# Experts' down product and two gate/up blocks in three f32r passes, with the orders of all engines rewritten (Mamba2 block gated by a mixture of experts)

## The chip, the cores and the metric

One Trainium2 chip, 8 cores, one launch. Each core takes one half (128 tokens) of one of four sequences. The cores do not talk to each other. The metric is the device time of the slowest core, in microseconds.

## The reference

`x` is (4, 256, 256) in float32. What is computed, in short form:

```python
xn = layernorm(x)
# s: a Mamba2 layer and an MLP, each with its residual
xz = rmsnorm(xn) @ in_proj.T              # z 2048, x 2048, B 64, C 64, dt 32
xBC = silu(causal_conv4(xBC) + conv_b)
dt = softplus(dt + dt_bias); dA = exp(-exp(A_log) * dt)
h = dA * h + dt * x_t * B_t;  y = C_t . h + D * x_t     # 32 heads of 64 x 64
y = rmsnorm(y * silu(z)) @ out_proj.T
x1 = xn + y
s = x1 + (silu(g_) * u_) @ mlp_out.T      # g_, u_ = rmsnorm(x1) @ mlp_in.T, 1024 each
# g: 8 experts of width 176, two chosen per token, and a shared one of width 352
h = silu(xn @ wg.T) * (xn @ wu.T)         # all experts, 1760 columns in all
g = silu((h * routing weights) @ wd.T)
out = x + s * g
```

## The kernel before

A core holds its own 128 tokens (OWN) and the 128 ahead of them (PRE), whose conv and state it works out itself. All products run over 128-row tiles with tokens on one side. The scan is written as products with a matrix of decays: `scan` (DVE) makes running sums, `weigh_decays` (POOL) multiplies them with B.C, `carried` and `heads_out` (PE) are the products for the state brought in and for the own tokens.

One function, `build`, holds five bodies (`sync`, `vector`, `scalar`, `gpsimd`, `tensor`), one for each engine. A body first defines its steps as small functions and then calls them one by one: this hand-written list is the order of the engine, and an engine never passes a step that waits. Between engines stand semaphores, and PSUM is handed out by the table `FILL_ORDER`: each fill has a bank, and a step on PE waits until the bank's fill before has been read.

The steps that matter here:

- PE: `project_x(unit)` (units 0, 1 and "bc" in f32 as two-by-two products of 256 columns; units 2 to 7 in three f32r passes, hi.hi, hi.lo, lo.hi), `cumulate` (L1050, running sums of dt.A), `gate_z(q)`, `transpose_x(q)`, `expert_block(b)` (L1081, five blocks of 352 gate and 352 up columns, f32), `match_bc` (B.C), `carried`, `heads_out`, `project_out`, `experts_down` (L1148, 14 tiles, f32, 256 columns), `mlp_in` (f32r passes), `mlp_down`.
- ACT: `high_part_wx` (L772) rounds a unit's weights to f32r, `first_tap` and `silu_conv` are the conv's ends, `softplus_exp`, `softplus_log` (L777, L781) make dt, `decays` (L792) takes the exponentials, `place_bc` (L802), `scale_x`, `gate_silu`, `high_part_mi`.
- POOL: `low_part_wx` (L926) subtracts the rounded part, `add_last_tap`, `weigh_decays`, `add_squares`, `rstd_of_g` (L959, the norm ahead of out_proj), `rstd_of_1`.
- DVE: conv taps, dt between exp and log, `fold_squares` (L539), `residual`, `low_mi` (L562), `mlp_hidden`.
- SP issues the loads of all weights on one queue, in the order of its list; `load_decays` and `load_carried` read back the decay rows that ACT has stored.

The split that units 2 to 7 already have:

```python
def high_part_wx(unit):
    act.wait_ge(loaded_wx[WX_CHUNK_OF[unit]], 16)
    act.activation(wx_hi[:, X_SPLIT.index(unit), :], wx_sb[:, WX_AT[unit]:WX_AT[unit] + WX_SIZE[unit]],
                   ACT.Copy).then_inc(high_wx[unit], 1)
```

POOL then writes `wx_lo = wx_sb - wx_hi`, and PE multiplies three times instead of once. `wx_hi` and `wx_lo` lie over the places of `mi_sb` and `wd_sb`, so the loads of `mi` and `wd` wait on SP until PE has filled x units 2 to 7.

Of the kernel before, what the change touches and what calls it, by code (L numbers as in the profile page):

```python
# [7 lines left out]
F32 = mybir.dt.float32  # L8
# [4 lines left out]
P = 128  # L13
# [44 lines left out]

LAST_TAP_UNITS = (2, 3, 4, 5, 6, 7)
# [18 lines left out]
def build(nc, x, wx, wgu, wz, wd, wo, mi, mo, pack_a_in, pack_b_in, pack_c_in, decay_rows, out):  # L78
    with ExitStack() as ctx:
# [78 lines left out]
        acc = sb("acc", [P, RING, 2, SEQ])  # L158
        acc_bc = sb("acc_bc", [P, SEQ])
        last_tap = sb("last_tap", [P, 2, 2, SEQ])  # L160
        xsT = sb("xsT", [P, CT, SEQ])
# [14 lines left out]
        sg = wx_sb[:, FFALL:FFALL + 2 * BLK].rearrange("p (b n) -> p b n", b=2)  # L176
        gsq = m[:, 0:4, :, :].rearrange("p a b t -> p a (b t)")
        hT = xsT[:, :, 0:P]
# [27 lines left out]
        decays_in = [sem(f"decays_in{n}") for n in range(2)]  # L206
        high_mi = [sem(f"high_mi{n}") for n in range(MBLK)]
        split_mi = [sem(f"split_mi{n}") for n in range(MBLK)]
        stored = sem("stored")
        names = ("xr_high", "xr_split", "warm_ready", "power_ready", "ones_ready", "stats_step", "var_ready", "rstd_ready", "normed",  # L210
# [58 lines left out]
        def _(sp):  # L269
# [82 lines left out]
        def _(dve):  # L352
# [69 lines left out]
            def normalise():  # L422
# [115 lines left out]

            def fold_squares(q):  # L539
# [806 lines left out]
```

## Time and profile before

| what | us |
|---|---|
| three runs | 85.24, 85.10, 84.99 (median 85.1) |
| the profiled execution's own time | 84.66 |
| its span, slowest core (6) | 82.8 |
| spans of the eight cores | 82.0 to 82.8 |
| granted TensorE clock, every core | 1.000 |
| PE, DVE, ACT, POOL busy | 78.1, 57.5, 54.3, 43.7 |
| HBM over the span | 229 GB/s |

The span runs from a core's first to its last instruction. The profiled execution took 1.86 us more than its span, and was 0.44 us shorter than the median of the three runs. In the rows below an engine's line is the line of kernel.py, and `out<-in` the tiles; in a timeline the time in brackets is how long the engine stood idle before, and who released it.

### The profile page before, as it was taken

To read this page: it belongs to the slowest core of one execution; us is meant where nothing else is said; L and a number is where in the kernel's file an instruction comes from. 1 tells how busy PE (TensorE), PEld (TensorE's weight loads), DVE (VectorE), ACT (ScalarE), POOL (GpSimd) and SP (SyncE) were. 2 spreads that over 40 slices of the span, in tenths; PEclk is the share of its full clock that TensorE was granted. 3 is DMA by queue.
4 is the path that set the end of the run, shared out by engine and by line. 5 is a ranking of instruction groups with operands and counts; after the bars stand their busy time and mean duration, and the time that the engine had idled before them with its cause. 6 is when DMAs were issued, how large, how long until landed. Compare 5 with 4: busy or idle time off the path is not lost.

```text
span 82.8 us, 1592 instructions; the slowest of 8 cores (82.0 to 82.8 us)
## 1 busy us (share of the span) xinstructions
PE 78.1 (94%) x504; PEld 64.3 (78%) x504; DVE 57.5 (70%) x134; ACT 54.3 (66%) x125; POOL 43.7 (53%) x41
## 2 busy tenths in 40 slices
PE   5999997999999999999999999999999999999960
PEld 2336885999999666996989886598888888878950
DVE  0355735999799999979998999391544369943040
ACT  1436339959999899985897207999995077715300
POOL 1050508965853605980799789998970200970000
PEclk9999999999999999999999999999999999999999
DMA  0969999999937999999999999999999100000002
GB/s 8 262 159 273 282 317 343 318 349 313 350 143 230 210 282 245 253 210 337 402 335 352 337 344 359 301 337 349 352 333 400 44 0 0 4 8 0 0 0 63
DMA packets 4551, 19.04 MB, mean 230 GB/s; under 512 B 512, under 2 KB 1472, under 8 KB 3520
## 3 DMA queue, kind: packets, MB, share of 16 engines
q1 hardware_dynamic: 4160, 18.64, 71.6%
q10 hardware_dynamic: 384, 0.31, 1.2%
q8 instruction: 4, 0.07, 0.3%
q14 instruction: 3, 0.02, 0.1%
HBM read 18.79 MB, written 0.16 MB: 229 GB/s over the span
## 4 chain that ended last, share of the span: by engine, by line
PE 63%; DMA 10%; ACT 9%; DVE 7%; issue 3%; SPq 3%; ACTq 1%; DVEq 0%
PE bank L1078 15%; DMA wx_sb<-in_wx 10%; PE bank L1135 8%; PE bank L1154 7%; PE bank L1106 5%; PE bank L1116 5%; ACT acc L694 5%; PE bank L1171 5%; PE bank L1067 4%; PE bank L1190 4%; DVE acc L365 4%; PE bank L1090 3%; PE bank L1174 2%; ACT wx_hi L774 2%; PE bank L1126 2%
## 5 line engine op out<-in xcount | busy, mean ns | idle before, releaser
L365 DVE SCALAR_TENSOR_TENSOR acc<-bank,pack_b,acc 128x255 f32<-128x255 f32 (+2 forms) x36 | 15.0, 469 | 2.7 <-ACT acc L694 2.1
L1078 PE MATMUL bank<-wgu_sb,xr 128*128 128x352 f32 x40 | 12.7, 464 | 0.1
L920 POOL TENSOR_TENSOR acc<-acc,last_tap 128x506 f32<-128x506 f32 x6 | 7.6, 1266 | 9.2 <-DVE acc L365 9.2
L1078 PEld LDWEIGHTS bank<-wgu_sb,xr 128*128 128x128 f32 x40 | 7.3, 190 | 3.8 <-DVE acc L365 0.3
L935 POOL TENSOR_TENSOR m<-m,s_own 128x512 f32<-128x512 f32 x8 | 10.0, 1276 | 0.3 <-DVE m L381 0.3
L929 POOL TENSOR_TENSOR wx_lo<-wx_sb,wx_hi 128x512 fp32r<-128x512 f32 x6 | 7.6, 1290 | 4.8 <-ACT wx_hi L774 4.8
L381 DVE TENSOR_TENSOR_SCAN m<-m,bank 128x512 f32<-128x512 f32 x8 | 9.4, 1200 | 0.0
L694 ACT ACTIVATE acc<-bank,pack_b 128x256 f32<-128x256 f32 x16 | 9.0, 572 | 0.0
L1067 PEld LDWEIGHTS bank<-xrT,wz_sb 128*128 128x128 f32 x64 | 7.6, 192 | 0.4
L1067 PE MATMUL bank<-xrT,wz_sb 128*128 128x128 f32 x64 | 7.8, 275 | 0.0
L1135 PE MATMUL bank<-wo_sb,cp 128*128 128x256 f32 x32 | 7.6, 382 | 0.0
L1038 PE MATMUL bank<-xrT_hi,wx_hi 128*128 128x256 f32 x24 | 7.1, 295 | 0.6 <-POOL wx_lo L929 0.6
L1040 PE MATMUL bank<-xrT_hi,wx_lo 128*128 128x256 f32 x24 | 6.8, 282 | 0.0
L1039 PE MATMUL bank<-xrT_lo,wx_hi 128*128 128x256 f32 x24 | 6.7, 281 | 0.0
L733 ACT ACTIVATE wo_sb<-wo_sb,pack_c 128x256 f32<-128x256 f32 x16 | 6.7, 500 | 0.0
L716 ACT ACTIVATE wx_sb<-bank,factor 128x352 f32<-128x352 f32 x5 | 2.8, 552 | 5.9 <-PE bank L1078 5.8
L1196 PE MATMUL bank<-warm 128*128 128x512 bf16 x15 | 5.7, 547 | 1.0 <-POOL warm L951 1.0
L1154 PE MATMUL bank<-wd_sb,xsT 128*128 128x256 f32 (+1 forms) x28 | 6.5, 379 | 0.0
L1135 PEld LDWEIGHTS bank<-wo_sb,cp 128*128 128x128 f32 x32 | 5.8, 190 | 0.7
L697 ACT ACTIVATE last_tap<-bank,pack_b 128x253 f32<-128x253 f32 x12 | 5.9, 491 | 0.0
L1154 PEld LDWEIGHTS bank<-wd_sb,xsT 128*128 128x128 f32 (+1 forms) x28 | 5.2, 190 | 0.7
L1038 PEld LDWEIGHTS bank<-xrT_hi,wx_hi 128*128 128x128 f32 x24 | 4.5, 188 | 1.0 <-issue 0.8
(140 smaller groups left out, 172.8 us busy)
## 6 DMA issues: line engine op xcount, KB each, us to landing
wgu_sb<-in_wgu SPq DMA_DIRECT2D x5, 704.0 KB, 16.4
wz_sb<-in_wz SPq DMA_DIRECT2D x2, 1024.0 KB, 16.6
m<-decay_rows SPq DMA_DIRECT2D x2, 1024.0 KB, 11.1
wo_sb<-in_wo SPq DMA_DIRECT2D x2, 1024.0 KB, 21.0
mi_sb<-in_mi SPq DMA_DIRECT2D x2, 1024.0 KB, 29.4
wd_sb<-in_wd SPq DMA_DIRECT2D x2, 896.0 KB, 25.3
wx_sb<-in_wx SPq DMA_DIRECT2D x3, 512.0 KB, 9.7
cp<-decay_rows SPq DMA_DIRECT2D x2, 512.0 KB, 12.6
```

The costliest lines, as they stand in the source:

```text
L365: ins = dve.scalar_tensor_tensor(a, pb[:, jj * SEQ:jj * SEQ + SEQ - s], conv_w[:, tile, TAPS - 1 - s:TAPS - s], a, ALU.mult, ALU.add)
L381: made(dve.tensor_tensor_scan(place, place, bank[FILLS["eye"][0]][:, :], 0.0, ALU.mult, ALU.add), "scanned")
L694: ins = act.activation(conv_place(unit, jj), pb[:, jj * SEQ:jj * SEQ + SEQ], ACT.Identity, bias=conv_b[:, tile:tile + 1], scale=conv_w[:, ...
L920: made(pool.tensor_tensor(place, place, last_tap_place(unit)[:, :, TAPS - 1:SEQ], ALU.add), "last_tap_ready")
L929: pool.tensor_tensor(wx_lo[:, n, :], wx_sb[:, WX_AT[unit]:WX_AT[unit] + WX_SIZE[unit]], wx_hi[:, n, :].bitcast(F32), ALU.subtract).then_in ...
L935: made(pool.tensor_tensor(m[:, d, :, :], m[:, d, :, :], s_own[:].unsqueeze(1).to_broadcast([P, 4, P]), ALU.mult), "m_ready")
L1038: pe.matmul(pb[:, at], hi[:, k, cols], xrT_hi[:, k, :], start=(k == 0), stop=False)
L1040: ins = pe.matmul(pb[:, at], lo[:, k, cols], xrT_hi[:, k, :], start=False, stop=(k == KH - 1))
L1067: ins = pe.matmul(pb[:, n * P:n * P + P], wz_sb[:, k, j * P:j * P + P], xrT[:, k, P:SEQ], start=(k == 0), stop=(k == KH - 1))
L1078: ins = pe.matmul(pb[:, 0:BLK], xrawT[:, k, :], w[:, gu, k, :], start=(k == 0), stop=(k == KH - 1))
L1135: ins = pe.matmul(pb[:, 0:HID], g[:, q, n * P:n * P + P], wo_sb[:, j, :], start=(j == 0), stop=(j == CT - 1))
L1154: ins = pe.matmul(pb[:, 0:HID], hT[0:size, t, :], wd_sb[0:size, t, :], start=(t == 0), stop=(t == FT - 1))
```

## The change

1. `experts_down` goes from 14 f32 matmuls of 256 columns to 42 f32r ones. `wd` is rounded on ACT in four pieces (`high_part_wd`: 1024, 768, 1024, 768 columns) and its rest made on POOL (`low_part_wd`) in `wd_sb`'s own place; `wd_hi` lies over `acc`, `acc_bc` and `last_tap`. `hidden_t` on ACT writes the rounded hidden values, `low_hidden_t` on DVE the rest.
2. Expert blocks 3 and 4 do gate and up in three f32r passes: 12 matmuls of 352 columns for 4. ACT rounds them (`high_part_gu`, four steps of 704 columns) into the places of blocks 1 and 0, once PE has read those; DVE makes the rest (`low_part_gu`). The tokens are split by `high_xraw` (ACT) and `low_xraw` (POOL).
3. The lists of all five bodies, SP's loads and `FILL_ORDER` are rewritten.
4. Smaller: `sg` gets a tile of its own; the OWN half of the normalisation is scaled on ACT; `wdg`'s weighing goes from ACT to POOL; the MLP's products run gate 0, gate 1, up 0, up 1; `variance_1` stands behind all four `low_mi`.

```diff
+WD_PIECES = ((0, 4), (4, 7), (7, 11), (11, FT))
+GU_SPLIT = {3: 1, 4: 0}
...
+        gu_hi = {b: sb_over(wgu_at + old * GUB * 4, f"gu_hi{b}", [P, GUB], F32R) for b, old in GU_SPLIT.items()}
+        gu_lo = {b: sb_over(wgu_at + b * GUB * 4, f"gu_lo{b}", [P, GUB], F32R) for b in GU_SPLIT}
+        xraw_hi, xraw_lo = (sb(n, [P, KH, P], F32R) for n in ("xraw_hi", "xraw_lo"))
+        wd_hi = sb_over(acc_at, "wd_hi", [P, FT, HID], F32R)
+        wd_lo = sb_over(wd_at, "wd_lo", [P, FT, HID], F32R)
...
+            def low_hidden_t(n):
...
+                ins = dve.tensor_tensor(hT_lo[:, at, :], pb[:, 0:full * P].rearrange("p (m t) -> p m t", m=full), hT_hi[:, at, :].bitcast(F32), ALU.subtract)
...
+            def low_part_gu(b, gu):
+                dve.wait_ge(high_gu[b], gu + 1)
+                cols = slice(gu * KH * BLK, (gu + 1) * KH * BLK)
+                dve.tensor_tensor(gu_lo[b][:, cols], wgu_sb[:, b, cols], gu_hi[b][:, cols].bitcast(F32),
+                                  ALU.subtract).then_inc(split_gu[b][gu], 1)
...
+            def high_part_wd(n):
+                act.wait_ge(loaded_wd[2 * WD_PIECES[n][0] // FT], 16)
+                reached(act, "xs_ready", UNITS)
+                reached(act, "bc_ready", 2)
+                tiles = slice(*WD_PIECES[n])
+                act.activation(wd_hi[:, tiles, :], wd_sb[:, tiles, :], ACT.Copy).then_inc(high_wd[n], 1)
...
+            def high_part_gu(b, gu):
+                act.wait_ge(loaded_gu[b], 16)
+                await_full(act, ("up", GU_SPLIT[b]))
+                cols = slice(gu * KH * BLK, (gu + 1) * KH * BLK)
+                act.activation(gu_hi[b][:, cols], wgu_sb[:, b, cols], ACT.Copy).then_inc(high_gu[b], 1)
...
+            def low_part_wd(n):
+                pool.wait_ge(high_wd[n], 1)
+                tiles = slice(*WD_PIECES[n])
+                pool.tensor_tensor(wd_lo[:, tiles, :], wd_sb[:, tiles, :], wd_hi[:, tiles, :].bitcast(F32), ALU.subtract).then_inc(split_wd[n], 1)
...
             def gate_or_up(b, gu, key):
...
+                if b in GU_SPLIT:
+                    pe.wait_ge(split_gu[b][gu], 1)
+                    reached(pe, "xraw_split")
+                    hi, lo = (w.rearrange("p (g k n) -> p g k n", g=2, k=KH)[:, gu] for w in (gu_hi[b][:], gu_lo[b][:]))
+                    for k in range(KH):
+                        pe.matmul(pb[:, 0:BLK], xraw_hi[:, k, :], hi[:, k, :], start=(k == 0), stop=False)
+                        pe.matmul(pb[:, 0:BLK], xraw_hi[:, k, :], lo[:, k, :], start=False, stop=False)
+                        ins = pe.matmul(pb[:, 0:BLK], xraw_lo[:, k, :], hi[:, k, :], start=False, stop=(k == KH - 1))
...
             def experts_down(tiles):
...
+                    pe.matmul(pb[:, 0:HID], hT_hi[0:size, t, :], wd_hi[0:size, t, :], start=(t == 0), stop=False)
+                    pe.matmul(pb[:, 0:HID], hT_hi[0:size, t, :], wd_lo[0:size, t, :], start=False, stop=False)
+                    ins = pe.matmul(pb[:, 0:HID], hT_lo[0:size, t, :], wd_hi[0:size, t, :], start=False, stop=(t == FT - 1))
...
             project_x(0)
-            project_x("bc")
             project_x(1)
             cumulate()
+            project_x("bc")
             project_x(2)
-            project_x(7)
+            expert_block(1)
             project_x(3)
+            transpose_x(0)
             project_x(4)
+            gate_z(1)
             project_x(5)
-            gate_z(1)
+            match_bc()
+            expert_block(3)
+            carried(0)
             project_x(6)
             gate_z(0)
-            transpose_x(0)
+            project_x(7)
+            transpose_x(1)
+            heads_out(0)
             expert_block(0)
-            match_bc()
+            carried(1)
...
```

On ACT, early, before (`score` is the router's exponential, `e` the one of softplus, `lnu` its logarithm, `wx_hi` the rounding of an x unit, `acc` the first tap of the conv):

```order
L790 ACTIVATE score<-bank,factor 128x8 [waits bank_full2,factor_step,v_ready]
L779 ACTIVATE e<-c_ 128x64 [waits neg_ready]
L783 ACTIVATE lnu<-u 128x64 [waits u_ready]
L774 ACTIVATE wx_hi<-wx_sb 128x512 [waits loaded_wx2]
L694 ACTIVATE acc<-bank,pack_b 128x256 [waits loaded_b,bank_full3]
```

and now:

```order
L862 ACTIVATE score<-bank,factor 128x8 [waits bank_full3,factor_step,v_ready]
L835 ACTIVATE wx_hi<-wx_sb 128x512 [waits loaded_wx2]
L851 ACTIVATE e<-c_ 128x64 [waits neg_ready]
L841 ACTIVATE xraw_hi<-xr 128x256 [waits bank_free1,bank_free0]
L820 ACTIVATE pack_b<-pack_b 128x32 [waits loaded_b]
L855 ACTIVATE lnu<-u 128x64 [waits u_ready]
L744 ACTIVATE acc<-bank,pack_b 128x256 [waits loaded_b,bank_full4]
```

The first rounding of an x unit, with its wait for the load of chunk 2 (units 2 and 3), now stands ahead of softplus instead of behind it.

SP's loads, before, from the third wx chunk on:

```order
L273 DMA wx_sb<-in_wx 128x1024 x3
L283 DMA wgu_sb<-in_wgu 128x1408
L280 DMA wz_sb<-in_wz 128x2x1024
L283 DMA wgu_sb<-in_wgu 128x1408
L280 DMA wz_sb<-in_wz 128x2x1024
L289 DMA m<-decay_rows 128x2048
```

and now:

```order
L289 DMA wx_sb<-in_wx 128x1024 x2
L299 DMA wgu_sb<-in_wgu 128x1408 x3
L289 DMA wx_sb<-in_wx 128x1024
L296 DMA wz_sb<-in_wz 128x2x1024
L305 DMA m<-decay_rows 128x2048
```

Three expert blocks (0, 1, 3) go ahead of the last wx chunk and of the first half of wz; the second half of wz goes far back.

POOL's end, before (`m` holds the squares, `norms` the sums and roots):

```order
L948 TENSOR_TENSOR m<-m 128x512 [waits gsq_ready]
L948 TENSOR_TENSOR m<-m 128x512 [waits gsq_summed,gsq_ready]
L961 TENSOR_TENSOR norms<-norms,power 128x1 [waits bank_free3]
L965 TENSOR_TENSOR norms<-norms,power 128x1 [waits var1_ready]
L970 TENSOR_TENSOR x_state<-x_state,xr 128x256 [waits bank_free7,bank_free5]
```

and now:

```order
L1058 TENSOR_TENSOR m<-m 128x512 [waits gsq_ready]
L1058 TENSOR_TENSOR m<-m 128x512 [waits gsq_summed,gsq_ready]
L1030 TENSOR_TENSOR wd_lo<-wd_sb,wd_hi 128x768 [waits high_wd1]
L1030 TENSOR_TENSOR wd_lo<-wd_sb,wd_hi 128x1024 [waits high_wd2]
L1071 TENSOR_TENSOR norms<-norms,power 128x1 [waits bank_free4]
L1030 TENSOR_TENSOR wd_lo<-wd_sb,wd_hi 128x768 [waits high_wd3]
L1075 TENSOR_TENSOR norms<-norms,power 128x1 [waits var1_ready]
```

Two low parts of `wd` now stand between the sums of squares and `rstd_of_g` (L1071), a third ahead of `rstd_of_1` (L1075).

## Rows read from the trace of the kernel before

**Rows 1.** The page: busy time by engine; granted clock in 40 slices.
```profile
PE 78.1 (94%) x504; PEld 64.3 (78%) x504; DVE 57.5 (70%) x134; ACT 54.3 (66%) x125; POOL 43.7 (53%) x41
...
PEclk9999999999999999999999999999999999999999
```

**Rows 2.** Chain that ended last, core 6: start us, us, what.
```profile
3.06 8.63 DMA wx_sb<-in_wx
...
30.84 2.56 PE bank L1078 x8
...
33.41 1.78 PE bank L1067 x16
...
35.19 0.87 PE bank L1090 x8
...
66.89 3.02 PE bank L1154 x14
...
71.31 0.94 PE bank L1171 x4
...
77.28 2.25 PE bank L1190 x20
```

**Rows 3.** Stretch 10 to 15: busy us of PE, PEld, DVE, ACT, POOL, PEclk, DMA share, GB/s.
```profile
10.00:15.00 5.00, 4.40 (x27) 3.72 (x26) 2.71 (x8) 3.52 (x8) 2.32 (x2) 1.00 1.01 330
```

**Rows 4.** Timeline of PE, 12 to 37: start us, us, line, op [idle before, releaser].
```profile
12.59 0.30 PE L1054 MATMUL bank<-lnu,pack_c 128*128 128x32 f32 x2
...
13.94 0.36 PE L1038 MATMUL bank<-xrT_hi,wx_hi 128*128 128x256 f32 x1 [0.60 <-POOL wx_lo L929]
14.14 0.28 PE L1039 MATMUL bank<-xrT_lo,wx_hi 128*128 128x256 f32 x1
14.26 0.28 PE L1040 MATMUL bank<-xrT_hi,wx_lo 128*128 128x256 f32 x1
...
35.90 1.06 PE L1106 MATMUL bank<-s_pre,x_state 128*128 128x128 f32 x8
```

**Rows 5.** Timeline of ACT, 9 to 27, same columns.
```profile
9.47 0.26 ACT L779 ACTIVATE e<-c_ 128x64 f32<-128x64 f32 x1 [0.54 <-DVE c_ L466]
9.99 0.26 ACT L783 ACTIVATE lnu<-u 128x64 f32<-128x64 f32 x1 [0.26 <-DVE u L470]
11.72 0.63 ACT L774 ACTIVATE wx_hi<-wx_sb 128x512 fp32r<-128x512 f32 x1 [1.48 <-DMA wx_sb<-in_wx]
...
13.24 1.15 ACT L774 ACTIVATE wx_hi<-wx_sb 128x512 fp32r<-128x512 f32 x2
...
26.84 0.56 ACT L694 ACTIVATE acc<-bank,pack_b 128x256 f32<-128x256 f32 x1
```

**Rows 6.** Timeline of DVE, the last step ahead of the running sums of da.
```profile
11.02 0.23 DVE L492 SCALAR_TENSOR_TENSOR lnu<-dt,pack_b 128x64 f32<-128x64 f32 x1
```

**Rows 7.** The page, part 6: DMA issues, KB each, us from issue to landing.
```profile
wgu_sb<-in_wgu SPq DMA_DIRECT2D x5, 704.0 KB, 16.4
...
wx_sb<-in_wx SPq DMA_DIRECT2D x3, 512.0 KB, 9.7
```

**Rows 8.** Timeline of ACT, 29 to 36 us.
```profile
29.06 0.55 ACT L716 ACTIVATE wx_sb<-bank,factor 128x352 f32<-128x352 f32 x1 [0.47 <-PE bank L1078]
...
33.16 0.30 ACT L804 ACTIVATE s_own<-bank 128x128 f32<-128x128 f32 x1
...
35.56 1.35 ACT L722 ACTIVATE xsT<-xsT,pack_c 128x128 f32<-128x128 f32 x4
```

**Rows 9.** Timeline of POOL, 64 to 72 us.
```profile
64.68 0.55 POOL L961 TENSOR_TENSOR norms<-norms,power 128x1 f32<-128x1 f32 x1 [3.04 <-DVE norms L552]
70.31 1.46 POOL L965 TENSOR_TENSOR norms<-norms,power 128x1 f32<-128x1 f32 x1 [5.08 <-DVE norms L582]
```

**Rows 10.** Timeline of DVE, the later two low parts of the MLP's weights.
```profile
70.14 2.40 DVE L565 TENSOR_TENSOR mi_lo<-mi_sb,mi_hi 128x1024 fp32r<-128x1024 f32 x2
```

**Rows 11.** Timeline of POOL, three low parts of 512 columns.
```profile
13.95 3.80 POOL L929 TENSOR_TENSOR wx_lo<-wx_sb,wx_hi 128x512 fp32r<-128x512 f32 x3 [0.26 <-ACT wx_hi L774]
```

More of the change, by code:

```diff
@@ L175, in build @@
         h = wx_sb[:, 0:FFALL]
-        sg = wx_sb[:, FFALL:FFALL + 2 * BLK].rearrange("p (b n) -> p b n", b=2)
         gsq = m[:, 0:4, :, :].rearrange("p a b t -> p a (b t)")
-        hT = xsT[:, :, 0:P]
+        hT_hi, hT_lo = (sb_over(xsT_at, f"hT{n}", [P, CT, SEQ], F32R)[:, :, n * P:n * P + P] for n in range(2))
         gm = xr[:, OWN, :]
@@ L206, in build @@
         decays_in = [sem(f"decays_in{n}") for n in range(2)]
+        high_wd, split_wd = ([sem(f"{n}_wd{k}") for k in range(len(WD_PIECES))] for n in ("high", "split"))
+        high_gu = {b: sem(f"high_gu{b}") for b in GU_SPLIT}
+        split_gu = {b: [sem(f"split_gu{b}_{g}") for g in range(2)] for b in GU_SPLIT}
         high_mi = [sem(f"high_mi{n}") for n in range(MBLK)]
@@ L394, in expert_hidden @@
                 await_read(dve, ("g", b))
+                for unit in {0: (0,), 1: (0, 1), 2: (1, "bc"), 3: ("bc", 2), 4: (2,)}[b]:
+                    await_full(dve, ("x", unit))
                 reached(dve, "comb_ready" if b < NE // 2 else "factor_step")
@@ L753, in begin, with scale_own, exp_of_a @@
                 act.preload_act_table_set("natural_log_exp_and_others")
+            def scale_own():
+                reached(act, "centred", 2)
+                reached(act, "rstd_ready")
+                made(act.activation(xr[:, OWN, :], xr[:, OWN, :], ACT.Copy, scale=rstd3[:, OWN:OWN + 1]), "own_normed")
+            def exp_of_a():
                 act.wait_ge(loaded_b, 16)
                 made(act.activation(exp_a, exp_a, ACT.Exp), "exp_a_ready")
-                act.wait_ge(loaded_a, 16)
-                for k in range(KH):
-                    ins = act.activation(wdg_sb[:, k, 0:HEADS], wdg_sb[:, k, 0:HEADS], ACT.Copy, scale=small["ln1"][:, k:k + 1])
-                made(ins, "wdg_ready")
             def place_xr():
@@ L823, in high_part_mi @@
                 act.wait_ge(loaded_mi[b], 16)
+                for block in GU_SPLIT:
+                    await_full(act, ("up", block))
                 await_full(act, ("up", 2 * b))
@@ L843, in _ @@
             begin()
+            scale_own()
+            place_eye()
             place_xr()
@@ L882, in _ @@
+            silu_z(0)
+            first_tap(7)
+            gate_silu(3)
+            silu_conv(6)
+            scale_x(1)
+            gate_silu(0)
+            scale_x(2)
+            silu_conv(7)
+            high_part_wd(0)
+            high_part_wd(1)
+            gate_silu(2)
+            scale_x(3)
+            square(0)
+            high_part_gu(4, 0)
+            silu_z(2)
+            high_part_gu(4, 1)
+            square(1)
+            hidden_t(0)
+            scale_out(0)
             silu_z(3)
-            silu_z(2)
@@ L920, in add_last_tap, with weigh_dt @@
                 made(pool.tensor_tensor(place, place, last_tap_place(unit)[:, :, TAPS - 1:SEQ], ALU.add), "last_tap_ready")
+            def weigh_dt():
+                pool.wait_ge(loaded_b, 16)
+                pool.wait_ge(loaded_a, 16)
+                for k in range(KH):
+                    w = wdg_sb[:, k, 0:HEADS]
+                    ins = pool.tensor_tensor(w, w, small["ln1"][:, k:k + 1].to_broadcast([P, HEADS]), ALU.mult)
+                made(ins, "wdg_ready")
             def low_xr():
```

292 lines of the change are left out of this document (161 added, 131 removed).

## Prediction

> **What bounds the kernel now.** I read the busy times first. PE is busy 94% of the span and has the clock in its full setting in all 40 slices [rows 1]; no other engine is above 70%. So what is taken off PE can show, and every pause that PE gains shows too. The chain of waits says the same in order of time: it opens with the transfer of the wx weights until 11.7 us, and from 27.6 on it is PE's own line to its last product, which ends at 77.28 + 2.25 = 79.53; the result and its store fill the 3.3 us behind it [rows 2]. The weak place is early. Between 10 and 15 us PE is busy 4.40 of 5 us while the loads run at 330 GB/s with all engines taken [rows 3], so no load lands sooner than its place in the queue allows. PE stands idle there because rounded weights are late: 0.60 us ahead of the first split unit, at 13.94 [rows 4]. ACT shows why: it has finished softplus (exp at 9.47, log at 9.99), then waits 1.48 us for the third wx chunk and starts rounding at 11.72 [rows 5]. The dt chain after the exp hides in this wait: the last DVE step ends at 11.02 + 0.23 = 11.25 [rows 6], and PE makes the running sums at 12.59 [rows 4] without waiting for it.
>
> **The change: what PE saves.** An f32 product of 256 columns costs 3.02 / 7 = 0.43 us [rows 2] (the row counts two instructions for one). An f32r pass of 256 columns follows the one before by 14.26 - 14.14 = 0.12 [rows 4]. Three cost 0.36, so the 14 tiles of the down product save 14 x 0.07 = 1.0 us. An expert block in f32 takes 2.56 [rows 2]. No row shows an f32r pass of 352 columns. The nearest are 0.12 for 256 and 0.94 / 4 = 0.235 for 512 [rows 2, 4]; between them by columns it is 0.163. Twelve make 1.96, a saving of 0.6 a block; at the upper end, 0.235, they would make 2.8 and lose 0.25 a block. I take 0.163, since 0.12 and 0.235 stand nearly as their columns. Saved in all: about 2.2 us.
>
> **What the orders cost early.** In ACT's new list one rounding of an x unit, which waits for chunk 2, stands ahead of softplus's exp. Nothing ahead of that chunk in SP's list is changed, so it still lands at about 11.7. The rounding takes (1.15 - 0.10) / 2 = 0.53 (rows on ACT overlap by 0.10 [rows 5]), so exp starts at 12.25 instead of 9.47. From exp's start to the end of the DVE chain is 11.25 - 9.47 = 1.78, so the running sums can start at 14.0. PE reaches them at 12.59 less the 0.87 of the "bc" product, now behind them, 11.7, and stands idle for 2.3 us. The next block, 1, waits for its load: behind chunk 2 come 512 + 704 + 704 KB [rows 7], 1.97 MB, at 330 GB/s 6.0 us, so 17.7. These pauses alone eat the saving. What decides is ACT's list.
>
> From the landing of chunk 2 to the end of the "bc" silu ACT took 26.84 - 11.72 = 15.12 us [rows 5]. The new list holds the same steps up to there, less one rounding (0.53), plus exp, the rounding of the tokens, exp of A and log (0.52 at least, as 9.47 to 9.99; four steps of 0.15 to 0.3, I take 0.9), plus two roundings of 704 columns, which cost between 0.53, as 512, and twice that: I take 0.73 each, by columns. That is 15.12 - 0.53 + 0.9 + 1.46 = 16.95, so the silu of "bc" ends at 28.7. Behind it stand a gate silu (0.55 - 0.10 = 0.45), a rounding and a silu of 512 (0.53 each, both taken as the rounding), the four scalings (1.35 - 0.10 = 1.25) and the two copies of B.C (0.30 each less overlaps, 0.4) [rows 8]. PE can start `carried(0)` at 28.7 + 3.16 = 31.8. Before, it started at 35.90 [rows 4], but with other work done by then.
>
> **What is left for PE from there.** Before: 79.53 - 35.90 = 43.6. To this come the steps that the new list has not done yet: units 6 and 7 (12 x 0.12 = 1.44 each), z 0 and z 3 (1.78 each), blocks 0 and 2 (2.56 each), one transposition (0.87) [rows 2, 4], 12.4. Off go blocks 1 and 3, done by then (5.1), and the savings still to come, 1.0 and 0.6. That is 49.3, and PE ends at 31.8 + 49.3 = 81.1, 1.6 later than before.
>
> **Two costs of the tail.** The MLP's variance now waits for four low parts on DVE instead of two, 2.40 us more [rows 10], while PE has one more product group of 6 x 0.235 = 1.41 to cover it: 0 to 1.0, I take 0.3, as there was no wait before. And POOL and DVE now both subtract weights from 45 us on. What this costs is seen once: `rstd_of_1` took 1.46 instead of the 0.55 of its twin [rows 9] while DVE was at two low parts [rows 10], 0.9 more. New meetings on the path: none to two, 0 to 1.8; I take one, 0.9. Page "SBUF — State Buffer" of the Trainium skill, section "SBUF: two separate sides", has a rule for it: GpSimd and a DVE operation with two inputs in SBUF share a port pair as an exclusive lock for a whole instruction. The trace agrees in this one meeting, and what it would do here in full is the second rival.
>
> The other edits I put at nothing: DVE's low parts of the expert blocks and hidden values, with DVE at 70%; ACT's new roundings of wd and of block 4, as ACT is at 66% and no longer leads after `carried(0)`; the later loads, since SP's queue carries the same bytes and only its order changes. If their cover is gone, they fall on PE one step (0.5 to 1.0 us) at a time; that is in the upper part of the range.
>
> Sum: 1.6 + 0.3 + 0.9 = +2.8 us against the profiled execution, 84.66 + 2.8 = 87.46. That execution was 0.44 under the median of 85.1, so against the median **87.9 us**. With both tail costs at nothing and the list 0.4 shorter it is 86.3; with both at their upper ends (1.0 and 1.8) 89.5. That is this case's own range.
>
> **Rivals.**
>
> 1. *Faster: ACT's list does not lead.* If chunk 2 were there by 9.4 us, as for the exp of before, ACT's list and `carried(0)` would start 2.3 earlier, at 29.5, and the low parts would be made well ahead, so that the tail costs fall away. PE then ends at 29.5 + 49.3 = 78.8, 0.7 earlier: 84.0 for the execution, 84.4 against the median. It decides from `carried(0)` at 79.53 - 49.3 = 30.2. For it: PE's saving of 2.2 us is real, and my list is a sum of many small steps. Against it: the 1.48 us wait at 11.72 [rows 5] and the full queue [rows 3].
> 2. *Slower still: POOL holds up the norm.* Two low parts of wd, 768 and 1024 columns, stand ahead of `rstd_of_g`. At 3.80 / 3 = 1.27 for 512 [rows 11] they take 1.9 and 2.5, 4.4 us. If DVE's folds must wait out the first and the root the second, this is 4.4 in a place where POOL stood idle for 3.04 before [rows 9]: 1.4 more on the path through the residual, 89.3. It needs the high parts of wd to come late, which ACT's list (two of them near its end) makes likely enough; against it, the folds and the low parts may miss each other.
> 3. *The passes save nothing*: 0.235 for 352 columns. Block 4 then loses 0.25 instead of gaining 0.6, and block 3 lies ahead of `carried(0)` in ACT's shadow: 0.85 more, 88.8.
> 4. *The clock falls after the longer pauses.* PE would stand idle for 2.3 us at 11.7 to 14.0, where 0.60 left the clock at full [rows 1, 4]. Five us at half clock cost 2.5, 90.4.
>
> **How the numbers follow.** The forecast 0.58, rival 1 0.13, rival 2 0.17, rival 3 0.04, rival 4 0.04, and 0.04 that gain and loss meet within 0.3%, about what a measurement of this kernel can tell from no change. Slower is 0.58 + 0.17 + 0.04 + 0.04 = 0.83, faster 0.13, same 0.04. The range runs from 85.6 (below the forecast's 86.3, for errors of the list) to 90.2, beyond rival 2's 89.3; rival 1, the no-change case and rival 4 are left out, about 0.2.
>
> **What would show it.** Right: ACT idle until about 11.7 ahead of a rounding with exp right behind it; running sums on PE at about 14.0 after an idle of 2 us, with the clock still full; block 1 not before 17.5; `carried(0)` at 31 to 32.5; f32r passes of 352 columns 0.16 apart; PE's last product ending at about 82.3. Wrong: `carried(0)` before 30, or a PE that waits for loads or for wd's low parts between 35 and 70 us.

## The result, and the profile after

The change took 87.55 us at the median (86.83 to 90.28), beside 85.06 for the kernel before on the same chip: a ratio of 1.026, with an interval of 1.019 to 1.033. The 90.28 is an execution in a slower state of the chip, and all ratios here leave such executions out. So the change is slower, by 1.9 to 3.3%. The profiled execution took 87.4 us, with a span of 85.6 on core 2, its slowest.

The page of the changed kernel, its lines for the busy times and for the granted clock:

```profile
PE 78.4 (92%) x526; PEld 66.1 (77%) x526; DVE 63.6 (74%) x144; ACT 60.4 (71%) x133; POOL 53.8 (63%) x48
...
PEclk9999999579999999999999999999999999999999
```

PE is as busy in us as before (78.4 beside 78.1 [rows 1]), though the passes take work off it, and two slices near 17 us now show less than the full clock. The timelines of core 2 (start, duration, line, operation, in brackets the idle time before it and what ended it) show where this begins. ACT first:

```profile
11.13 0.63 ACT L835 ACTIVATE wx_hi<-wx_sb 128x512 fp32r<-128x512 f32 x1 [2.38 <-DMA wx_sb<-in_wx]
11.67 0.24 ACT L851 ACTIVATE e<-c_ 128x64 f32<-128x64 f32 x1
...
12.24 0.24 ACT L855 ACTIVATE lnu<-u 128x64 f32<-128x64 f32 x1
...
30.66 0.26 ACT L877 ACTIVATE s_pre<-bank 128x128 f32<-128x128 f32 x1
```

ACT stands idle until the third wx chunk lands at 11.13, rounds it, and only then comes softplus's exp, 2.2 us later than before [rows 5]. The last row is the copy of B.C without which `carried(0)` can't start. PE:

```profile
13.58 0.38 PE L1170 MATMUL bank<-lnu,pack_c 128*128 128x32 f32 x2 [1.87 <-DVE lnu L513]
...
16.15 0.41 PE L1155 MATMUL bank<-xrT_lo,wx_hi 128*128 128x256 f32 x1
16.36 0.41 PE L1156 MATMUL bank<-xrT_hi,wx_lo 128*128 128x256 f32 x1
...
18.31 2.53 PE L1203 MATMUL bank<-wgu_sb,xr 128*128 128x352 f32 x8
```

The running sums wait 1.87 us for the dt chain, where they did not wait before [rows 4]. Passes of 256 columns then follow each other in 0.21 instead of 0.12 us, and block 1 starts at 18.31. Further on:

```profile
28.84 0.32 PE L1197 MATMUL bank<-gu_lo,xraw_hi 128*128 128x352 f32 x1
29.00 0.32 PE L1198 MATMUL bank<-gu_hi,xraw_lo 128*128 128x352 f32 x1
...
31.07 1.13 PE L1231 MATMUL bank<-s_pre,x_state 128*128 128x128 f32 x8 [0.30 <-ACT s_pre L877]
...
35.92 0.39 PE L1154 MATMUL bank<-xrT_hi,wx_hi 128*128 128x256 f32 x1 [0.50 <-DVE acc L381]
```

Passes of 352 columns start 0.16 apart. `carried(0)` starts at 31.07, right behind ACT's copy, and unit 7 waits 0.50 for the conv's taps on DVE. At the end:

```profile
78.57 0.41 PE L1310 MATMUL bank<-pack_a,acc 128*128 128x128 f32 x2 [0.29 <-DVE acc L632]
...
79.93 2.84 PE L1319 MATMUL bank<-wz_sb,x_state 128*128 128x128 f32 x24
```

The chain of waits of the same kernel (start, us, what):

```profile
15.23 6.16 DMA decay_rows<-warm
21.41 9.45 DMA m<-decay_rows
...
32.02 2.31 DVE m L397 x2
...
80.09 2.25 PE bank L1319 x20
```

PE's last product ends at 80.09 + 2.25 = 82.34, 2.8 later than before [rows 2]. The chain now runs through the decay rows, which are stored at 15.23 and are back as `m` at 21.41 + 9.45 = 30.86. DVE scans them from there on (the last two of three scans from 32.02), and the taps of unit 7 stand behind these scans on DVE. This holds for core 2 alone: from z 0's start to unit 7's it is 2.44 us there (33.48 to 35.92), and 1.70 to 1.73 on the other seven cores, where PE does not wait for these taps.

### The profile page after: what moved, and what is told of

Same layout as the page of the kernel before. It is cut to its first block, busy times and chain, and to the rows that moved or that the text cites. A ratio compares the mean times of both kernels' runs of the same rounds, so it can differ in the third digit from the quotient of the medians.

```text
span 85.6 us, 1685 instructions; the slowest of 8 cores (84.4 to 85.6 us)
## 1 busy us (share of the span) xinstructions
PE 78.4 (92%) x526; PEld 66.1 (77%) x526; DVE 63.6 (74%) x144; ACT 60.4 (71%) x133; POOL 53.8 (63%) x48
## 4 chain that ended last, share of the span: by engine, by line
PE 53%; DMA 28%; DVE 6%; issue 4%; ACT 3%; SPq 2%; ACTq 0%; DVEq 0%
DMA m<-decay_rows 11%; DMA wx_sb<-in_wx 9%; PE bank L1260 9%; DMA decay_rows<-warm 7%; PE bank L1203 6%; PE bank L1241 5%; PE bank L1300 5%; PE bank L1183 4%; PE bank L1319 4%; PE bank L1231 3%; PE bank L1215 3%; DVE m L397 3%; PE bank L1303 2%; PE bank L1251 2%; PE bank L1283 2%
## 5 line engine op out<-in xcount | busy, mean ns | idle before, releaser
L1045 POOL TENSOR_TENSOR m<-m,s_own 128x512 f32<-128x512 f32 x8 | 11.3, 1433 | 0.7 <-DVE m L397 0.6
L1007 POOL TENSOR_TENSOR acc<-acc,last_tap 128x506 f32<-128x506 f32 x6 | 8.8, 1469 | 1.0 <-DVE acc L381 1.0
L1030 POOL TENSOR_TENSOR wd_lo<-wd_sb,wd_hi 128x1024 fp32r<-128x1024 f32 (+1 forms) x4 | 8.6, 2158 | 0.6 <-ACT wd_hi L806 0.6
L1154 PE MATMUL bank<-xrT_hi,wx_hi 128*128 128x256 f32 x24 | 8.2, 343 | 0.5 <-DVE acc L381 0.5
L1203 PE MATMUL bank<-wgu_sb,xr 128*128 128x352 f32 x24 | 7.7, 463 | 0.0
L1155 PE MATMUL bank<-xrT_lo,wx_hi 128*128 128x256 f32 x24 | 7.2, 298 | 0.0
L759 ACT ACTIVATE xsT<-acc 128x512 f32<-128x512 f32 x8 | 5.0, 629 | 1.4 <-POOL acc L1007 1.3
L1203 PEld LDWEIGHTS bank<-wgu_sb,xr 128*128 128x128 f32 x24 | 4.3, 190 | 2.1 <-issue 0.2
L1154 PEld LDWEIGHTS bank<-xrT_hi,wx_hi 128*128 128x128 f32 x24 | 5.1, 213 | 0.9 <-DVE acc L381 0.7
L772 ACT ACTIVATE xsT<-xsT,pack_c 128x128 f32<-128x128 f32 x16 | 5.1, 389 | 0.7 <-PE bank L1215 0.7
```

The source lines that it names most:

```text
L1007: made(pool.tensor_tensor(place, place, last_tap_place(unit)[:, :, TAPS - 1:SEQ], ALU.add), "last_tap_ready")
L1030: pool.tensor_tensor(wd_lo[:, tiles, :], wd_sb[:, tiles, :], wd_hi[:, tiles, :].bitcast(F32), ALU.subtract).then_inc(split_wd[n], 1)
L1045: made(pool.tensor_tensor(m[:, d, :, :], m[:, d, :, :], s_own[:].unsqueeze(1).to_broadcast([P, 4, P]), ALU.mult), "m_ready")
L1154: pe.matmul(pb[:, at], hi[:, k, cols], xrT_hi[:, k, :], start=(k == 0), stop=False)
L1155: pe.matmul(pb[:, at], hi[:, k, cols], xrT_lo[:, k, :], start=False, stop=False)
L1203: ins = pe.matmul(pb[:, 0:BLK], xrawT[:, k, :], w[:, gu, k, :], start=(k == 0), stop=(k == KH - 1))
```

## The experiments

Two points on PE carry the comparisons: the start of `carried(0)`, and the start of PE's last row in the timeline (a group of final products, 79.93 above). Both are means over the eight cores of the one profiled execution of each kernel, in us (for e6 over cores 0 to 3). The change was run twice, and its two rows agree within 0.01; but the cores of one execution lie 1 us and more apart, so differences under 0.2 are not read. The ratio is of times, against the kernel before.

| kernel | ratio [interval] | `carried(0)` | last row | from one to the other |
|---|---|---|---|---|
| before | 1 | 35.46 | 76.68 | 41.22 |
| the change | 1.026 [1.019, 1.033] | 31.11 | 79.32 | 48.21 |
| the change again (e8) | 1.033 [1.025, 1.041] | 31.11 | 79.31 | 48.20 |
| softplus first (e1) | 1.027 [1.019, 1.034] | 30.77 | 78.87 | 48.10 |
| pause filled (e2) | 1.034 [1.027, 1.040] | 31.18 | 79.31 | 48.13 |
| down product in f32 (e3) | 1.041 [1.032, 1.049] | 30.98 | 80.54 | 49.57 |
| blocks 3, 4 in f32 (e4) | 1.041 [1.033, 1.048] | 30.96 | 79.55 | 48.60 |
| e1 and earlier loads (e5) | 1.022 [1.016, 1.027] | 30.20 | 78.64 | 48.43 |
| e5 and B, C earlier (e6) | 1.019 [1.009, 1.030] | 30.00 | 78.90 | 48.90 |
| all in f32, new orders (e9) | 1.056 [1.049, 1.063] | 30.93 | 80.86 | 49.93 |
| mended (e10) | 1.021 [1.015, 1.026] | 29.62 | 77.93 | 48.31 |

The work between the two points is the same in the change, e1, e2, e5, e6 and e10, and took 48.1 to 48.9. So, with 48.2, 76.68 - 48.2 = 28.5 is where `carried(0)` would have to start for the end to come as in the kernel before.

**Softplus ahead of the rounding.** On ACT's list:

```diff
             score_exp()
-            high_part_wx(3)
+            exp_of_a()
             softplus_exp()
             high_xraw()
-            exp_of_a()
             softplus_log()
+            high_part_wx(3)
             first_tap(0)
```

> The changed kernel, with softplus (exp, log) put back ahead of the first rounding of an x unit on ACT. Theory A (the wait for the wx chunk ahead of exp is what costs): exp runs at about 9.0 instead of 11.7, the running sums on PE at about 11.8 instead of 13.6, PE's pause of 1.9 us there is gone and the clock stays at its full setting on all cores. ACT's list from the landing on is 0.8 shorter, but block 1 still waits for its load until about 17.4, so carried(0) starts only 0.3 to 0.7 earlier than 31.1; the decays are stored 0.8 earlier, and the 0.5 us that unit 7 waits on PE at 35.9 goes. Time 0.6 to 1.2 us less than the changed kernel: 86.3 to 86.9. Rival B (PE's early pause and the low clock themselves are the cost): all of 1.9 and the 1.0 of the slow products come back, 2.5 to 2.9 less, 84.7 to 85.0. Rival C (the loads decide alone): nothing changes, 87.4 to 87.7.

PE's timeline of this kernel, core 3:

```profile
11.90 0.30 PE L1170 MATMUL bank<-lnu,pack_c 128*128 128x32 f32 x2
...
14.98 0.36 PE L1154 MATMUL bank<-xrT_hi,wx_hi 128*128 128x256 f32 x1 [1.27 <-POOL wx_lo L1024]
...
17.92 2.60 PE L1203 MATMUL bank<-wgu_sb,xr 128*128 128x352 f32 x8 [1.27 <-DMA wgu_sb<-in_wgu]
```

The running sums are back at 11.90 without a wait, so the order on ACT was what held them. The granted clock was 1.00 between 10 and 20 us on all cores. But the pause comes back in two places: 1.27 us for a low part of wx on POOL, and 1.27 for block 1's load. `carried(0)` gains 0.34 and the end 0.45; the ratio does not differ from the change's. The order on ACT explains the pause, not the loss.

**The pause filled.** Ahead of the running sums PE gets eight more of the wide products that stand at the kernel's start:

```diff
+            reached(pe, "first_zeroed")
+            open_clock_gate(8)
             cumulate()
```

> The changed kernel, with eight products of the warming kind put on PE into its pause ahead of the running sums, so that PE is busy there. Theory A: the granted clock stays at its full setting between 13 and 18 us on all cores; unit 2 is done 1.0 us earlier on the cores that had the low clock, but block 1 then waits for its load until 17.4 and carried(0) still waits for ACT's copy of B.C, within 0.2 us of 31.1. Time the same within 0.3 us. Rival B (the low clock is part of the loss): 0.8 to 1.0 us less. Rival C (the added products delay the running sums): up to 0.5 more.

The granted clock was 1.00 between 10 and 20 us on all cores, and nothing else moved: 31.18 and 79.31 beside 31.11 and 79.32. The low clock of the change cost nothing that reached the end.

**The down product in f32 again, all else as changed.** In `experts_down`, with the roundings and low parts of `wd` and of the hidden values gone from ACT, DVE and POOL:

```diff
-                    pe.matmul(pb[:, 0:HID], hT_hi[0:size, t, :], wd_hi[0:size, t, :], start=(t == 0), stop=False)
-                    pe.matmul(pb[:, 0:HID], hT_hi[0:size, t, :], wd_lo[0:size, t, :], start=False, stop=False)
-                    ins = pe.matmul(pb[:, 0:HID], hT_lo[0:size, t, :], wd_hi[0:size, t, :], start=False, stop=(t == FT - 1))
+                    ins = pe.matmul(pb[:, 0:HID], hT[0:size, t, :], wd_sb[0:size, t, :], start=(t == 0), stop=(t == FT - 1))
```

> The changed kernel with the experts' down product back in one f32 pass of 14 products, without the steps that split its weights and hidden values on ACT, POOL and DVE; all else as changed. Theory A (the passes save 0.36 us in all, as the rows of the three groups show, 5.49 against 5.85): 0.2 to 0.5 us more. The prediction's term: 1.0 more. Rival (the low parts on POOL hold up DVE and the norm): 0.5 to 1.4 less.

PE's timelines, first of the changed kernel, then of this one: the last whole group of the output projection, and the first product of the MLP, with the rest of the down product between them.

```profile
62.83 1.89 PE L1260 MATMUL bank<-wo_sb,cp 128*128 128x256 f32 x8
...
71.98 0.47 PE L1300 MATMUL bank<-mi_hi,x1T 128*128 128x512 f32 x1
```

```profile
63.22 1.89 PE L1249 MATMUL bank<-wo_sb,cp 128*128 128x256 f32 x8
...
73.20 0.58 PE L1285 MATMUL bank<-mi_hi,x1T 128*128 128x512 f32 x1
```

From one to the other it is 9.15 in passes and 9.98 in f32. So the passes of the down product save 0.83: more than the expectation's 0.36, less than the prediction's 1.0. The whole stretch behind `carried(0)` is 1.36 longer, but part of that lies ahead of the down product, where this edit changes nothing: unit 7 waits 0.17 to 0.95 for its taps on four cores here, and on one core of the change.

**Blocks 3 and 4 in f32 again.**

```diff
-GU_SPLIT = {3: 1, 4: 0}
+GU_SPLIT = {}
```

and the steps `high_xraw`, `low_xraw`, `high_part_gu` and `low_part_gu` go.

> The changed kernel with expert blocks 3 and 4 back in f32, without the steps that split their weights and the tokens on ACT, DVE and POOL; all else as changed. Theory A (a block saves about 0.4 on PE, but its two roundings stand in ACT's list ahead of B.C): ACT's list ahead of carried(0) is 1.7 shorter, block 3 takes 2.4 instead of 2.0, and PE itself becomes the bound there: carried(0) at 30.8 to 31.2, block 4 0.4 longer, in sum 0 to 0.5 us more. The prediction's terms (0.6 a block): 0.6 to 1.2 more. Rival (the splits on ACT and DVE are the loss): 0.5 to 1.5 less.

Behind `carried(0)`, where block 4 stands, it is 0.39 longer; `carried(0)` itself is 0.15 earlier without block 3's roundings and low parts, no more than in e3 (0.13), whose edit lies behind it. So splitting block 3 gained nothing ahead of `carried(0)`, where PE waits anyway.

**Loads in another order, on top of e1.** On SP's queue, from the fourth wx chunk on:

```diff
             load_wx(3)
-            load_gu(0)
             load_gu(1)
             load_gu(3)
             load_wx(4)
             load_wz(0)
             load_decays(0)
             load_carried()
             load_decays(1)
+            load_gu(0)
             load_gu(2)
```

> The kernel of e1_softplus_first, with the load of block 0, which is used last, put behind the decays in SP's list, so that blocks 1 and 3, the last wx chunk and the first half of wz each come 0.72 MB sooner (2.2 us at 330 GB/s). In e1 PE waited 1.27 us for block 1 and 0.67 us for wz ahead of 25 us, and carried(0) did not move (31.0 against 31.1). Theory A (ACT's list, up to the copy of B.C at 30.8, holds carried(0)): both pauses go, but PE then waits as long for the silu of bc; carried(0) stays within 0.3 of 31.0 and the time within 0.4 of e1. Rival (the loads hold it): carried(0) 1.3 to 1.9 earlier, and the time 1.3 to 1.9 less than e1.

PE's timeline, core 2:

```profile
14.96 0.36 PE L1154 MATMUL bank<-xrT_hi,wx_hi 128*128 128x256 f32 x1 [0.99 <-POOL wx_lo L1024]
...
21.00 1.06 PE L1215 MATMUL bank<-pack_a,xsT 128*128 128x128 f32 x8 [0.57 <-ACT xsT L759]
...
27.29 0.68 PE L1222 MATMUL bank<-cT,bT 64*128 64x128 f32 x4 [0.57 <-ACT cT L757]
...
39.06 2.61 PE L1203 MATMUL bank<-wgu_sb,xr 128*128 128x352 f32 x8 [0.91 <-DMA wgu_sb<-in_wgu]
```

The wait for block 1's load is gone, and PE now waits for three results of POOL and ACT: 0.99 us for a low part of wx, 0.57 for the silu of x 0 and 0.57 for the copy of C. `carried(0)` starts 0.57 earlier than in e1, which is between what the two expectations said. Only 0.23 of it reaches the last row: block 0's load, put back, now holds PE at 39.06, by 0.91 here, 1.16 on core 4 and 0.26 on core 7.

**B and C earlier, on top of e5.** ACT rounds unit 2 ahead of unit 3, and `place_bc` moves up:

```diff
+            high_part_wx(2)
+            first_tap(0)
             high_part_wx(3)
-            first_tap(0)
-            high_part_wx(2)
...
             gate_silu(1)
+            place_bc()
             high_part_wx(7)
             silu_conv(2)
             scale_x(0)
-            place_bc()
```

> The kernel of e5_loads_earlier, with two moves more on ACT: unit 2 is rounded ahead of unit 3, and the copy of B.C stands right behind the first gate silu, ahead of a rounding, a silu and four scalings (2.3 us). Theory A: the copy is done 2.3 earlier, at about 28.6; PE then runs B.C (0.6) and block 3 (2.2) from the silu of bc, at about 27.5, so carried(0) starts at 30.2 to 30.5; 0.4 to 0.9 us less than e5. Rival (the loads or PE's own work hold it): the same as e5 within 0.2.

The granted clock of the profiled execution was 0.98 on cores 4 and 5, so only cores 0 to 3 are read: `carried(0)` at 30.00 and the last row at 78.90 there, beside 30.25 and 78.61 for the same cores of e5. PE's timeline, core 0:

```profile
20.91 1.07 PE L1215 MATMUL bank<-pack_a,xsT 128*128 128x128 f32 x8 [1.52 <-ACT xsT L759]
...
27.20 0.68 PE L1222 MATMUL bank<-cT,bT 64*128 64x128 f32 x4 [0.57 <-ACT cT L757]
...
34.55 0.39 PE L1154 MATMUL bank<-xrT_hi,wx_hi 128*128 128x256 f32 x1 [0.44 <-DVE acc L381]
```

PE now waits 1.52 for the silu of x 0, ahead of the same transposition, and still 0.57 for C. Behind `carried(0)` unit 7 waits 0.42 to 0.44 for its taps, on every core; in e5 it waits on none. So the 0.25 gained at `carried(0)` is lost there, and the expected gain did not come.

**The passes in the old orders.** The kernel before, with the down product in passes; block 4's up product and output 3 swap banks:

```diff
-      6), (("up", 4), 5), (("g", 3), 4), (("up", 3), 2), (("y", 2), 6), (("y", 3), 0), ...
+      6), (("up", 4), 0), (("g", 3), 4), (("up", 3), 2), (("y", 2), 6), (("y", 3), 5), ...
```

> The kernel before, with only the down product in three passes: its weights' high parts on ACT in the places of the conv's buffers, the low parts on DVE (three pieces) and POOL (one), the steps put where these engines had pauses at the end; loads, PE's order and all else as before. Theory A (the passes are worth 0.8 us on PE, as e3 showed when they were taken out; the loss of the change comes from its orders): 0.3 to 0.8 us less than the kernel before, or the same where the new steps meet POOL's. The prediction's term: 1.0 less. Rival (the splitting itself costs more than it saves): 0.3 to 1.5 more.

The ratio is 1.062 [1.051, 1.073]. PE's timeline of this kernel, core 3:

```profile
51.97 5.51 PE L1128 MATMUL bank<-wgu_sb,xr 128*128 128x352 f32 x12 [2.30 <-DVE cp L416]
...
60.69 1.99 PE L1185 MATMUL bank<-wo_sb,cp 128*128 128x256 f32 x8 [0.72 <-DVE hT L552]
```

PE waits 2.30 us for a bank that `scale_carried(2)` frees late, since the banks were swapped, and 0.72 for a low part of the hidden values. Behind the longer wait the granted clock fell on cores 2 and 3 (0.76 on core 3 from 50 to 57 us): the twelve products of this row take 5.51 there and 3.82 on the other cores. The run tells of this placing, not of the passes.

**The change again, and its orders without any split.** The second kernel has both edits of e3 and e4.

> The changed kernel once more, for a ratio beside these runs. Both theories: 1.02 to 1.03 of the kernel before.

> The changed kernel with all added f32r passes taken back (down product and blocks 3 and 4 in f32, none of their splitting steps): the new orders and loads alone. Theory A (the loss is the orders', and the passes give about 1 us back, 0.8 of it the down product's): 0.8 to 1.4 us more than the changed kernel, 1.035 to 1.05 of the kernel before. Rival (the splitting steps on ACT, DVE and POOL are the loss): under the changed kernel, 1.00 to 1.02 of the kernel before.

This one separates the two halves of the change. With no split at all the new orders put the last row at 80.86, 4.2 us behind the kernel before; the passes bring it back to 79.32, by 1.5. Behind `carried(0)` alone the means differ by 49.93 - 48.21 = 1.7, of which 0.25 is unit 7's wait for its taps. On the cores where unit 7 does not wait it is 49.4 to 49.6 beside 48.1, so the passes save about 1.4 there. By the times, 1.0557 / 1.0332 = 1.022 and 1.0557 / 1.0261 = 1.029 from the ratios, the passes are worth 2 to 3%. PE's timeline of the second, core 7, its slowest:

```profile
14.54 0.38 PE L1149 MATMUL bank<-lnu,pack_c 128*128 128x32 f32 x2 [2.57 <-DVE lnu L514]
...
36.86 0.39 PE L1133 MATMUL bank<-xrT_hi,wx_hi 128*128 128x256 f32 x1 [1.17 <-DVE acc L382]
```

The running sums wait 2.57 us, longer than in the change, and unit 7 waits 1.17 for its taps. Both are the longest of the eight cores: the other sums wait 1.14 to 2.22, and unit 7 waits on three more cores, 0.18 to 0.85.

**Mended.** e6 with block 3 in f32 and the transposition of x 0 behind unit 4:

```diff
-GU_SPLIT = {3: 1, 4: 0}
+GU_SPLIT = {4: 0}
...
-            transpose_x(0)
             project_x(4)
+            transpose_x(0)
```

> The kernel of e6_bc_earlier with block 3 back in f32 (ACT's list ahead of bc 1.4 us shorter, DVE 1.7 us free ahead of its first scans) and, on PE, the transposition of x 0 behind unit 4 instead of ahead of it, where PE waited 1.5 us for the silu of x 0. Theory A (ACT's list is what holds carried(0) once loads and softplus are in order): carried(0) at 28.0 to 28.6 instead of 29.8 (core 0), and of this 0.8 to 1.6 us reach the end: 84.7 to 85.6, 0.99 to 1.01 of the kernel before. Rival (DVE or the decays' loads hold the heads next): carried(0) earlier, but PE then waits as long ahead of the first heads_out at 36 to 38; 86.0 to 86.5.

`carried(0)` comes at 29.62, the earliest of all, but on core 0 (29.70) 1.1 to 1.7 later than expected. PE's timeline, core 2:

```profile
21.37 0.39 PE L1150 MATMUL bank<-xrT_hi,wx_hi 128*128 128x256 f32 x1 [1.86 <-DVE acc_bc L381]
```

The pause has moved once more: unit 4 waits 1.86 for a bank that DVE's taps of B and C free. The kernel stays 2% slower than the one before.

**Ten tiles in passes, in the old orders.** The kernel before, with tiles 4 to 13 of the down product in passes and no banks changed:

```diff
+WD_PIECES = ((4, 7), (7, 11), (11, FT))
...
+                    if t < WD_PIECES[0][0]:
+                        ins = pe.matmul(pb[:, 0:HID], hT[:, t, :], wd_sb[:, t, :], start=(t == 0), stop=False)
```

> The kernel before, with the down product's tiles 4 to 13 in three passes and tiles 0 to 3 left in f32; all banks, loads and orders as before, except that ACT rounds three pieces in its pause from 63.2 to 66.8 us, DVE makes the low parts of the hidden values, of tiles 4 to 6 and of 7 to 10 between its folds and the residual, POOL that of 11 to 13 behind the norm, and PE transposes x1 two tiles later. e7 lost to its own placing (PE waited 2.3 us for a bank and 0.7 for a low part), and told nothing of the passes. Theory A (the passes are worth 0.8 us for 14 tiles, and the old orders have room for ten of them only in this pause): PE ends 0.2 to 0.6 earlier; time 0.2 to 0.6 less than the kernel before, 0.993 to 0.998. Rival (the low parts hold up the norm and the residual, so that the passes' gain is used up): the same within 0.2, or up to 1.0 more.

The ratio is 1.015 [1.010, 1.019]. The timelines of DVE and POOL around the norm ahead of out_proj, core 4:

```profile
64.75 0.94 DVE L563 TENSOR_TENSOR wd_lo<-wd_sb,wd_hi 128x768 fp32r<-128x768 f32 x1
65.62 0.14 DVE L578 TENSOR_SCALAR norms<-bank 128x1 f32<-128x1 f32 x1
65.69 1.21 DVE L563 TENSOR_TENSOR wd_lo<-wd_sb,wd_hi 128x1024 fp32r<-128x1024 f32 x1
```

```profile
65.84 1.46 POOL L1011 TENSOR_TENSOR norms<-norms,power 128x1 f32<-128x1 f32 x1 [3.45 <-DVE norms L578]
...
71.79 2.59 POOL L1015 TENSOR_TENSOR norms<-norms,power 128x1 f32<-128x1 f32 x1 [2.69 <-DVE norms L608]
```

A low part on DVE stands ahead of the variance (65.62), a second beside the root on POOL, which takes 1.46 where it took 0.55 and starts 1.16 later than before [rows 9]. The second root takes 2.59 on cores 2, 4 and 7, and 1.46 on the others. PE reaches the MLP at 70.61 on this core, where core 6 of before did at 69.56, and on the same three cores it waits another 0.80 inside it for hidden values. In the mean `carried(0)` starts as before, at 35.46, and the last row at 77.86, 1.2 later. So the passes do not pay in the old orders either, at least not with the low parts in these places.

## Why the prediction came out, step by step

- **ACT's list early.** The order of events was as worked out: exp right behind the first rounding, 11.67 (12.25 predicted, as chunk 2 landed 0.6 earlier); running sums 13.58 (14.0) after 1.87 of idle (2.3); block 1 at 18.31 (17.7); `carried(0)` at 31.07 on this core (31.8). The clock, forecast to stay full, fell.
- **"What decides is ACT's list"** is the step that failed in part. It decided the pause at the running sums (e1), but not the start of `carried(0)`: there ACT's list, the loads of block 1 and wz, POOL's low parts and DVE's taps finish close together. In the change ACT's copy comes last, but PE waits only 0.30 for it. e1, e5, e6 and e10 each take one away, and PE then waits for the next: 1.27 for POOL and 1.27 for a load, 0.57 and 1.52 for a silu, 1.86 for taps. All of them together, with block 3 in f32, brought 31.11 to 29.62. Rival 1 put the balance at 30.2, which is 76.68 - 46.9 = 29.8 in the table's measure (46.9 is worked out below); with the stretch as long as it proved it is 28.5, which no kernel here reached.
- **What PE saves** held for the pass, 0.16 for 352 columns against 0.163, and rival 3 falls with it. The terms were somewhat too large: 0.83 for the down product (e3) against 1.0, 0.3 to 0.4 for block 4 (e4) against 0.6, about 1.4 in all behind `carried(0)` (e9) against 1.6.
- **The stretch from `carried(0)` to the end.** In the measure of the table the prediction's terms make 41.22 + 12.4 - 5.1 - 1.6 = 46.9, and 48.1 with its 1.2 for the tail. Measured: 48.21, and 48.1 on seven of the eight cores. The size is right by luck, as **neither of the tail's two terms came about.** The first, 0.3 for a variance behind four low parts, seems to be there, as PE waits 0.29 inside the MLP (at 78.57). But that wait has another cause. DVE in the changed kernel:

```profile
75.20 0.15 DVE L624 TENSOR_SCALAR norms<-norms 128x1 f32<-128x1 f32 x1
...
77.94 0.88 DVE L632 SCALAR_TENSOR_TENSOR acc<-bank,norms,acc 128x256 f32<-128x256 f32 x2 [0.24 <-PE bank L1303]
```

  The variance (75.20) is done in time: DVE itself waits 0.24 for PE's last MLP product before the multiply at 77.94, for which PE then waits. That is the new order of the MLP's products, and PE waits 0.28 or 0.29 there in every kernel with the new orders, on all cores. The second term, 0.9 for a meeting of POOL and DVE on the path, cost nothing either. They did meet. The timelines of POOL and DVE:

```profile
62.46 2.01 POOL L1030 TENSOR_TENSOR wd_lo<-wd_sb,wd_hi 128x768 fp32r<-128x768 f32 x1
65.09 2.43 POOL L1030 TENSOR_TENSOR wd_lo<-wd_sb,wd_hi 128x1024 fp32r<-128x1024 f32 x1 [0.63 <-ACT wd_hi L806]
67.62 0.54 POOL L1071 TENSOR_TENSOR norms<-norms,power 128x1 f32<-128x1 f32 x1
```

```profile
61.70 3.58 DVE L590 TENSOR_TENSOR m<-m 128x256 f32<-128x256 f32 x4 [1.10 <-ACT m L788]
...
67.38 0.16 DVE L594 TENSOR_SCALAR norms<-bank 128x1 f32<-128x1 f32 x1 [0.42 <-PE bank L1269]
```

  Four folds took 3.58 where they took 1.41 in the kernel before, beside a low part of 768 columns on POOL that took 2.01 (1.9 by columns from [rows 11]). But the root (67.62) follows the variance (67.38 + 0.16) at once, at 0.54, and PE does not wait behind it. That also disposes of rival 2: the collision happened and was covered, though with nothing to spare, as the second low part ends at 65.09 + 2.43 = 67.52, when the variance comes. The extra time stands in e9 too, where nothing of `wd` is split: 49.93 beside 41.22 + 12.4 - 5.1 = 48.5. Of these 1.4, unit 7's wait is 0.3 in the mean and the MLP's 0.29. In the change, on the seven cores where unit 7 does not wait, the excess is 48.1 - 46.9 = 1.2: 0.29 in the MLP and 0.2 that the passes saved less than forecast. The other 0.7 no run here assigns.
- **The clock** (rival 4, given 0.04) fell on five of the eight cores, and cost nothing here. The windows of 15 to 20 us, of core 2 and of core 4 (busy us of PE, PEld, DVE, ACT, POOL, granted clock, DMA share, GB/s):

```profile
15.00:20.00 5.00, 5.00 (x21) 4.19 (x20) 4.05 (x13) 4.10 (x8) 3.41 (x4) 0.69 1.00 312
```

```profile
15.00:20.00 5.00, 4.53 (x23) 3.34 (x23) 4.05 (x13) 4.37 (x9) 3.16 (x3) 1.00 1.01 340
```

  0.69 is a stretch partly at 1.2 and partly at 2.4 GHz, 1.00 one wholly at 2.4. On core 4 PE does the units faster and then waits for block 1's load:

```profile
17.34 2.60 PE L1203 MATMUL bank<-wgu_sb,xr 128*128 128x352 f32 x8 [0.43 <-DMA wgu_sb<-in_wgu]
...
30.81 1.13 PE L1231 MATMUL bank<-s_pre,x_state 128*128 128x128 f32 x8 [0.29 <-ACT s_pre L877]
```

  Its `carried(0)` is 0.26 earlier than core 2's, as its chunk 2 landed 0.27 earlier (10.86 beside 11.13). The load and ACT covered the slow products; e2 says the same. So the mechanism of rival 4 was real, and its price was taken from PE alone, without its cover. In e7, where nothing covered the slower products, they took 1.7 longer.
- **The time** came near because two misses cancel, which is luck. On core 2, the slowest, `carried(0)` came 0.73 early (31.07 for 31.8), and from there to PE's end it took 82.34 - 31.07 = 51.27 instead of 49.3 + 1.2 = 50.5, 0.77 more. So PE ends at 82.34, where the forecast had 82.3. Nearly all of the 0.77 is core 2's late unit 7 (2.44 for 1.70 us), behind the decay rows' store and load. The prediction put the later loads at nothing, and its sign of being wrong, a PE that waits for loads behind 35 us, is not far from this wait. Of the 0.35 between 87.9 and 87.55, 0.29 is that the profiled execution lies 0.15 under the median of the runs instead of 0.44.

The loss is thus the new orders' 4.2 us, of which the passes give back 1.5. That several chains are tied ahead of `carried(0)` is shown by e1, e5, e6 and e10 for these moves, and e5 and e6 show that what is gained there can be lost again behind it. An order that brings `carried(0)` under 28.5 was not found, and none is shown to be impossible.

## What to carry to other kernels

Work that is moved earlier is only worth the pauses that it doesn't bring: fix one point on the path, work out when it must start for the change to break even, and hold every queue (here ACT, SP's loads, POOL, DVE's taps) against that point, not the one that was named first. A split into cheaper passes should be priced together with the orders that make room for it, and the two should be run apart, as e9 does. A wait or a lower clock costs only what nothing else covers, so its price is read from the next wait behind it: nothing in the change, 1.7 us in e7.

## What was not expected of the hardware

- After pauses of 1.73 to 2.13 us ahead of the running sums the granted clock fell on five cores, and after 1.36 to 1.40 on the other three it stayed; in e10 it was 1.00 on core 2 around a pause of 1.86 ahead of unit 4. The length of the pause alone does not decide: in the change's second execution (e8) the clock fell on core 3 after 1.50 and on core 0 after 1.79, and stayed on core 1 after 1.79 and on core 2 after 1.85. What else decides is open. A 256-column pass took 0.21 at the lower level and 0.12 at the higher.
- A root on a single element of each partition took 1.46 and 2.59 us on POOL while DVE subtracted weights (0.54 alone). Page "SBUF — State Buffer" of the Trainium skill, section "SBUF: two separate sides", has an exclusive lock of a port pair between such instructions; the three durations agree with it, and the folds at 3.58 do too.
- The store of 16 KB of decay rows took 6.16 us and its load back, 1024 KB, 9.45, on core 2's chain in the changed kernel.
